# The four pick matrices of a sequence from one VectorE comparison in place of four

## The chip, the cores and the metric

The kernel runs on one core of a Trainium2 chip. The metric is the time of one execution on the device in microseconds (us), as the median of several runs.

## What is computed

A small language-model tower over 16 sequences of 512 tokens with 256 channels, in float32. Each sequence goes through an embedding by hashed bigrams, a normalisation, a convolution with 31 dynamic taps per head and its feed-forward matrix, and then a transformer block that works on the 128 highest-scoring tokens alone:

```
    scores = x @ w_router
    _, idx = jax.lax.top_k(scores, CAP)                 # CAP = 128 (of 1024 positions there, 128 of the 512 here)
    x_sel = jnp.take_along_axis(x, idx[:, :, None], axis=1)
    h = rmsnorm(x_sel, g1)
    ...
    x_proc = x_sel + x_attn + x_ff
    out = x.at[jnp.arange(Bq)[:, None], idx].set(x_proc)
```

The selection isn't done with indices here. Each of a sequence's 512 tokens gets its rank, the number of tokens that score above it. A pick matrix per tile of 128 tokens then holds a 1 where the token's rank equals the column's number, 0 to 127. Multiplied with the tokens it gives the chosen rows, and transposed it puts the results back.

## The kernel before

All five engines run a program of their own, written by hand, and meet at semaphores. The work is a pipeline of five stages over the sequences: in step t, sequence t is in stage 0, t-1 in stage 1 and so on to t-4. Within a step the order on each engine is the order of the calls in its `step` function. Seven steps are written out, eight run in a hardware loop of two steps per turn, and five more are written out. There are thus 16 rounds of selection, one per sequence; a round is the time from one `select` to the next.

A sequence has four tiles (NT = 4) of 128 tokens. What the change and the prediction touch:

- `count_above` (L1005, VectorE) makes `rank`, 128 x 4, from the scores, which come back from memory as a row `sc_row`.
- `product` (L915, VectorE) makes the energies `en` of the next sequence but one. `product(s0, 1)` stands directly ahead of `select`, and its semaphore releases `add_stt` on GpSimd.
- `select` (L1015, VectorE) compares `iota`, 0 to 127 along the row, with the four columns of `rank`: one instruction per tile, 128 x 128 each, into `pick`.
- Behind it on VectorE: `gate` (L1067, L1072), `tap_max` (L923), `rms1` with `squares` (L1021), `product`, and `rms1b` (L1036), which makes `hn`.
- On GpSimd (POOL): `add_stt` (L497), `add_base` (L536), `sub_max` (L505), `rms` (L544), in this order.
- On TensorE (PE): `pick_rows` (L1348), four matmuls of 128 x 256 in float32, two records each, which add up in PSUM; `pick_t_rows` (L1356), four transposes; further back `turn` (L1364), which transposes `hn`.
- ScalarE's `xs_out` carries the chosen rows to SBUF as `xs`, which `squares` reads.

PE waits in `pick_rows` ahead of each of its four matmuls, so tile 0 can start when the first comparison is done. The input tiles `iota`, `rank` and the output `pick` lie in SBUF.

Of the kernel before, what the change touches and what calls it, by code (L numbers as in the profile page):

```python
# [16 lines left out]
def lm_tower_kernel(  # L17
# [27 lines left out]
    ALU = mybir.AluOpType  # L45
# [3 lines left out]
    P = 128  # L49
    NSEQ, L = x.shape  # L50
    NT = L // P
# [14 lines left out]
    CAP = 128  # L66
# [17 lines left out]
    with ctx:  # L84
        def sb(name, shape, dt=f32):
            return ctx.enter_context(nc.sbuf_tensor(name, shape, dt))
# [4 lines left out]
        def sem(name):  # L91
            return ctx.enter_context(nc.semaphore(name))
# [7 lines left out]
        iota = sb("iota", [P, P])  # L100
# [69 lines left out]
        rank = sb("rank", [P, NT])  # L170
        pick = sb("pick", [P, NT, CAP])
# [91 lines left out]
        pick_r = sem("pick_r")  # L263
# [42 lines left out]
        def some(value):  # L306

            return not isinstance(value, int) or value > 0
# [540 lines left out]
        def _(dve):  # L849
            V = nc.vector  # L850
# [145 lines left out]
            def count_above(s, p, j):  # L996

                if j == 0:
                    dve.wait_ge(scrow_in, 16 * s + 16)
                    dve.wait_ge(sc_r, 4 * s + 4)  # L1000
                    if some(4 * s):
                        dve.wait_ge(pick_r, 4 * s)
                if some(4 * s + j):
                    dve.wait_ge(rank_r, 4 * s + j)
                V.scalar_tensor_tensor(junk[:], sc_row[:], sc[p][:, j:j + 1], over[:, j, :],  # L1005
                                       ALU.subtract, ALU.is_gt, accum_out=rank[:, j:j + 1]).then_inc(rank_r, 1)

            def select(s):

                dve.wait_ge(rank_r, 4 * s + 4)  # L1010
                if some(s):
                    dve.wait_ge(xs_ps, s)
                    dve.wait_ge(pickt_ps, s)
                for j in range(NT):
                    V.tensor_scalar(pick[:, j, :], iota[:], rank[:, j:j + 1], None, ALU.is_equal)\  # L1015
                        .then_inc(pick_r, 1)

            def squares(s, src, i):
                if some(s):
                    dve.wait_ge(rr_r[i], s)  # L1020
                V.scalar_tensor_tensor(junk[:, 0:D], src[:], 1.0, src[:], ALU.mult, ALU.mult,  # L1021
                                       accum_out=ss[:, i:i + 1]).then_inc(ss_r[i], 1)
                dve.wait_ge(ss_r[i], s + 1)
                V.tensor_scalar(ms[:, i:i + 1], ss[:, i:i + 1], 1.0 / D, 1e-6, ALU.mult, ALU.add)\
                    .then_inc(ms_r[i], 1)

            def rms1(s):
                dve.wait_ge(xs_r, s + 1)
                dve.wait_ge(pick_r, 4 * s + 4)
                squares(s, xs, 0)  # L1030

            def rms1b(s):
# [53 lines left out]
            def step(t, p, on):  # L1086
# [44 lines left out]
                if on[2]:  # L1131
                    count_above(s2, p2, 0)
                if on[0]:
                    product(s0, 0)
                if on[2]:
                    count_above(s2, p2, 1)
                    count_above(s2, p2, 2)
                    count_above(s2, p2, 3)
                if on[0]:
                    product(s0, 1)  # L1140
                if on[2]:
                    select(s2)
# [4 lines left out]
                if on[2]:  # L1147
                    rms1(s2)
# [99 lines left out]
        def _(pe):  # L1248
# [93 lines left out]
            def pick_rows(s, p):  # L1342

                if some(s):
                    pe.wait_ge(o_r, s)
                for j in range(NT):
                    pe.wait_ge(pick_r, 4 * s + j + 1)
                    m = T.matmul(bb[0][:, 0:D], pick[:, j, :], x2[p][:, j, :], start=(j == 0), stop=(j == NT - 1))  # L1348
                m.then_inc(xs_ps, 1)

            def pick_t_rows(s):
                pe.wait_ge(pick_r, 4 * s + 4)
                if some(s):
                    pe.wait_ge(xat_r, s)
                for j in range(NT):
                    m = T.transpose(bb[1][:, j * P:(j + 1) * P], pick[:, j, :], eye[:])  # L1356
                m.then_inc(pickt_ps, 1)
# [104 lines left out]
            def step(t, p, on):  # L1462
# [39 lines left out]
                if on[3]:  # L1502
                    pick_rows(s3, p3)
                if on[2]:
                    band_t(s2, 7)
                if on[3]:
                    pick_t_rows(s3)
# [129 lines left out]
```

## Time and profile before

| | us |
|---|---|
| median of 3 runs (lowest to highest) | 1025.18 (1021.21 to 1026.15) |
| the profiled execution: time | 1023.53 |
| its span in the trace | 1021.7 |
| PE busy | 831.1 (81%) |
| VectorE (DVE) busy | 673.3 (66%) |
| GpSimd (POOL) busy | 518.6 (51%) |
| ScalarE (ACT) busy | 427.3 (42%) |

The mean granted clock of TensorE is 0.926 of full. Busy shares are means over the whole program; what a wait costs has to be read from a single round.

### The profile page before, as it was taken

How to read it: one execution, taken by the hardware profiler on the slowest of the kernel's cores; microseconds unless marked ns; L12 is line 12 of the kernel's file. 1: busy time of each engine (PE TensorE's matmuls, PEld its weight loads, DVE VectorE, ACT ScalarE, POOL GpSimd, SP SyncE). 2: the span in 40 equal slices, each digit the busy share in tenths (PEclk: the TensorE clock that was granted, in tenths of full speed). 3: DMA queues.
4: the chain of work that ended last, by engine and by line, in shares of the span. 5: the costliest groups of instructions: out<-in, count | busy, mean ns of one | idle time of the engine just before them, and what ended most of it. 6: DMA issues, size and time to landing. Idle time of an engine off the chain costs nothing. (4 is left out here: it accounts for less than half of the span.)

```text
span 1021.7 us, 24268 instructions
## 1 busy us (share of the span) xinstructions
PE 831.1 (81%) x8769; PEld 629.4 (62%) x8769; DVE 673.3 (66%) x1830; ACT 427.3 (42%) x1186; POOL 518.6 (51%) x446
## 2 busy tenths in 40 slices
PE   0447578999999998989797989979899999878675
PEld 0326455777777677667575767757577776666544
DVE  3333768686868687857677667867668787746421
ACT  0123244555555445543444436344454545433230
POOL 6153637565656564727455444756457473714120
PEclk9958799999999999989798998989899999989787
DMA  5245727272737364644427255462536463630000
GB/s 161 80 112 133 186 64 207 45 204 64 200 70 190 81 176 95 173 99 110 123 63 193 54 125 146 102 146 63 152 81 178 92 169 91 163 77 11 22 21 21
DMA packets 90273, 116.05 MB, mean 114 GB/s; under 512 B 9792, under 2 KB 69802, under 8 KB 90154
## 3 DMA queue, kind: packets, MB, share of 16 engines
q1 hardware_dynamic: 88106, 110.25, 41.6%
q0 software_dynamic: 2048, 4.20, 3.1%
q8 instruction: 77, 1.26, 0.6%
q14 instruction: 42, 0.34, 0.1%
HBM read 63.50 MB, written 50.92 MB: 112 GB/s over the span
## 5 line engine op out<-in xcount | busy, mean ns | idle before, releaser
L734 ACT ACTIVATE at<-bb,amax 128x128 f32<-128x128 f32 x256 | 90.4, 365 | 140.2 <-DVE amax L1041 140.2
L497 POOL TENSOR_TENSOR en<-en,stt_b 128x992 f32<-128x992 f32 x32 | 73.1, 2285 | 149.6 <-DVE en L915 149.6
L549 POOL TENSOR_TENSOR at<-at,arec 128x512 f32<-128x512 f32 x64 | 66.6, 1041 | 126.3 <-DVE arec L1046 126.3
L1439 PE MATMUL fb<-h_t,w 128*128 128x128 f32 x768 | 100.2, 287 | 4.3 <-DVE g_t L1072 2.8
L1311 PE MATMUL tb<-eye,rows 128*128 128x128 f32 x512 | 89.4, 301 | 16.8 <-DMA rows<-band_scratch 11.1
L1439 PEld LDWEIGHTS fb<-h_t,w 128*128 128x128 f32 x768 | 96.7, 203 | 6.7 <-DVE g_t L1072 3.2
L639 ACT ACTIVATE cols<-tb 128x512 f32<-128x512 f32 x128 | 76.5, 598 | 51.6 <-PE tb L1311 51.3
L915 DVE SCALAR_TENSOR_TENSOR en<-th,xb 128x496 f32<-128x496 f32 x64 | 42.9, 670 | 79.1 <-ACT th L669 79.1
L1311 PEld LDWEIGHTS tb<-eye,rows 128*128 128x128 f32 x512 | 60.8, 150 | 44.2 <-issue 14.4
L514 POOL TENSOR_TENSOR taps<-en,recs 128x496 f32<-128x496 f32 x64 | 64.1, 1025 | 45.6 <-DVE recs L931 45.6
L1325 PEld LDWEIGHTS cb<-cols,win 128*32 128x32 f32 x4096 | 70.9, 160 | 19.1 <-issue 16.9
L1041 DVE TENSOR_REDUCE amax<-bb 128x4 f32<-128x512 f32 x64 | 44.2, 690 | 55.6 <-PE bb L1395 35.1
L1325 PE MATMUL cb<-cols,win 128*32 128x32 f32 x4096 | 77.9, 230 | 3.3 <-ACT cols L639 3.0
L1395 PE MATMUL bb<-k_m,q_t 64*128 64x512 f32 x128 | 78.5, 696 | 0.0
L505 POOL TENSOR_TENSOR en<-en,mx 128x992 f32<-128x992 f32 x32 | 60.8, 1901 | 33.1 <-DVE mx L923 33.1
L475 POOL DMA_INDIRECT emb<-in_embed,idx_now x64 | 62.3, 973 | 22.3 <-issue 17.1
L1298 PE MATMUL xb<-pe_w,avg_t 64*128 64x248 f32 x512 | 68.1, 388 | 0.0
L1348 PE MATMUL bb<-x,pick 128*128 128x256 f32 x128 | 42.7, 445 | 28.0 <-DVE pick L1015 27.8
L1005 DVE SCALAR_TENSOR_TENSOR junk<-sc_row,sc,over 128x512 f32<-128x512 f32 x64 | 48.0, 750 | 25.5 <-DMA sc_row<-score_scratch 24.3
L1338 PE MATMUL cb<-fc,conv_t 128*128 128x256 f32 x256 | 62.2, 386 | 2.8 <-DVE v L939 2.8
L1407 PE MATMUL bb<-eye,at 128*128 128x128 f32 x256 | 43.2, 295 | 20.8 <-POOL at L549 20.8
L669 ACT ACTIVATE th<-xb 128x496 f32<-128x496 f32 x64 | 37.4, 585 | 50.2 <-PE xb L1298 49.8
(148 smaller groups left out, 1854.3 us busy)
## 6 DMA issues: line engine op xcount, KB each, us to landing
band_scratch<-taps SPq DMA_DIRECT2D x32, 1025.0 KB, 5.8
rows<-band_scratch SPq DMA_DIRECT2D x128, 256.0 KB, 4.5
win<-avg_scratch SPq DMA_DIRECT2D x32, 512.0 KB, 6.6
avg_scratch<-avg_n SPq DMA_DIRECT2D x32, 256.0 KB, 2.8
out<-base SPq DMA_DIRECT2D x32, 256.0 KB
sc_row<-score_scratch SPq DMA_DIRECT2D x16, 256.0 KB, 3.6
w<-in_w_t SPq DMA_DIRECT2D x2, 682.0 KB
emb<-in_embed,idx_now POOLq DMA_INDIRECT x64
```

The costliest lines, as they stand in the source:

```text
L475: G.indirect_dma_start(emb[:, j, :], None, embed, bass.IndirectOffsetOnAxis(ap=idx_now[:, j:j + 1], axis=0))\
L497: G.tensor_tensor(en[:, 2 * b:2 * b + 2, :], en[:, 2 * b:2 * b + 2, :], stt_b[:].unsqueeze(1).to_broadcast([P, 2, H * K]), ALU.add).then_i ...
L514: G.tensor_tensor(taps[:, j, 0:ROW].rearrange("p (h k) -> p h k", k=WIN)[:, :, 0:K], en[:, j, :].rearrange("p (h k) -> p h k", k=K), recs[ ...
L549: G.tensor_tensor(at[:, g % 2, :, :], at[:, g % 2, :, :], arec[:, 4 * g:4 * g + 4].unsqueeze(2).to_broadcast([P, 4, P]), ALU.mult)\
L639: A.activation(dst, src, ACT.Copy if not kw else ACT.Identity, **kw).then_inc(name, 1)
L734: A.activation(at[:, g % 2, c, :], bb[0][:, c * P:(c + 1) * P], ACT.Exp, bias=amax[:, 4 * g + c:4 * g + c + 1], accum_out=asum[:, 4 * g + ...
L1298: m = T.matmul(xb[:, r, 0:4 * HC * K].rearrange("p (i a x) -> p i a x", i=2, a=2)[:, :, a, :], avg_t[64 * r:64 * r + 64, a, j * P:(j + 1) ...
L1311: m = T.transpose(tb[:, c * P:(c + 1) * P], rows[:, n // 2, (4 * (n % 2) + c) * P:(4 * (n % 2) + c + 1) * P], eye[:])
L1325: m = T.matmul(cb[32 * c:32 * c + 32, 0, (2 * (j % 2) + a) * P + q * BL:(2 * (j % 2) + a) * P + (q + 1) * BL], win_rows[:, j * QB + q, :, ...
L1338: m = T.matmul(cb[:, 1, i * D:(i + 1) * D], conv_t[:, i, a, :], fc[:, a, :], start=(a == 0), stop=(a == 1))
L1395: T.matmul(bb[0][:], q_t[64 * r:64 * r + 64, a, :], k_m[64 * r:64 * r + 64, a, :, :].rearrange("p u k -> p (u k)"), start=False, stop=True ...
L1439: m = T.matmul(fb[:, (w * FR + c) * P:(w * FR + c + 1) * P], (w1, w2)[w][:, k, f * P:(f + 1) * P], h2_t[:, k, :], start=(k == 0), stop=(k ...
```

## The change

One tensor_tensor comparison writes all four pick matrices. `iota` is repeated over the tiles, and each rank is repeated along its row of 128. The semaphore `pick_r` counts one per sequence in place of four, and the waits on it follow. TensorE waits once, ahead of the first matmul of `pick_rows`.

```diff
@@ select
-                for j in range(NT):
-                    V.tensor_scalar(pick[:, j, :], iota[:], rank[:, j:j + 1], None, ALU.is_equal)\
-                        .then_inc(pick_r, 1)
+                V.tensor_tensor(pick[:], iota[:].unsqueeze(1).to_broadcast([P, NT, CAP]),
+                                rank[:].unsqueeze(2).to_broadcast([P, NT, CAP]), ALU.is_equal).then_inc(pick_r, 1)
@@ pick_rows
+                pe.wait_ge(pick_r, s + 1)
                 for j in range(NT):
-                    pe.wait_ge(pick_r, 4 * s + j + 1)
                     m = T.matmul(bb[0][:, 0:D], pick[:, j, :], x2[p][:, j, :], start=(j == 0), stop=(j == NT - 1))
@@ count_above, rms1, pick_t_rows
-                    if some(4 * s):
-                        dve.wait_ge(pick_r, 4 * s)
+                    if some(s):
+                        dve.wait_ge(pick_r, s)
...
-                dve.wait_ge(pick_r, 4 * s + 4)
+                dve.wait_ge(pick_r, s + 1)
...
-                pe.wait_ge(pick_r, 4 * s + 4)
+                pe.wait_ge(pick_r, s + 1)
```

No engine's instructions change places; VectorE has three fewer per round. On TensorE the waits move. There the program of before reads, at the second round (tb takes the transposed rows of the convolution, bb the chosen rows):

```order
L1311 MATMUL tb<-eye,rows 128x128 [waits cols_r,row_in1]
L1311 MATMUL tb<-eye,rows 128x128 x3
L1348 MATMUL bb<-x_1,pick 128x256 [waits pick_r,o_r]
L1348 MATMUL bb<-x_1,pick 128x256 [waits pick_r] x3
L1311 MATMUL tb<-eye,rows 128x128 [waits cols_r]
L1311 MATMUL tb<-eye,rows 128x128 x3
L1356 MATMUL bb<-eye,pick 128x128 [waits xat_r,pick_r]
```

At the same place on TensorE the changed program reads:

```order
L1310 MATMUL tb<-eye,rows 128x128 [waits cols_r,row_in1]
L1310 MATMUL tb<-eye,rows 128x128 x3
L1347 MATMUL bb<-x_1,pick 128x256 [waits pick_r,o_r]
L1347 MATMUL bb<-x_1,pick 128x256 x3
L1310 MATMUL tb<-eye,rows 128x128 [waits cols_r]
L1310 MATMUL tb<-eye,rows 128x128 x3
L1355 MATMUL bb<-eye,pick 128x128 [waits xat_r,pick_r]
```

The three matmuls behind the first no longer wait, and the first one waits for the whole of `pick`.

## Rows read from the trace of the kernel before

**Rows 1.** Waits: engine, line, waited for: us in total, times, longest us

```profile
PE bb L1348 <- DVE pick L1015: 27.8, 27, 1.5
...
PE bb L1392 <- issue: 12.8, 3, 4.5
...
DVE amax L1041 <- issue: 20.2, 3, 7.7
```

**Rows 2.** Stretches from one select to another: us, busy us per engine, PEclk, DMA

```profile
243.00:294.80 51.80, 48.23 (x550) 36.98 (x550) 40.87 (x114) 26.52 (x74) 31.54 (x27) 1.00 0.53 133
...
346.70:400.40 53.70, 50.03 (x552) 38.21 (x550) 41.04 (x114) 26.43 (x74) 31.63 (x27) 0.97 0.53 129
...
519.10:578.60 59.50, 52.20 (x551) 39.47 (x550) 42.70 (x114) 26.53 (x74) 31.56 (x27) 0.91 0.47 117
...
638.70:697.40 58.70, 51.14 (x550) 39.02 (x549) 41.32 (x113) 26.63 (x74) 31.61 (x27) 0.94 0.48 118
```

The busy columns are PE, PE's weight loads, VectorE, ScalarE and GpSimd.

**Rows 3.** Timeline of VectorE, round of 243 and next select: start, us, instruction

```profile
242.99 3.96 DVE L1015 TENSOR_SCALAR pick<-iota,rank 128x128 f32<-128x128 f32 x4
...
247.65 1.18 DVE L923 TENSOR_REDUCE mx<-en 128x32 f32<-128x992 f32 x1
248.74 0.42 DVE L1021 SCALAR_TENSOR_TENSOR junk<-xs 128x256 f32<-128x256 f32 x1
...
251.43 0.49 DVE L1036 TENSOR_SCALAR hn<-bb,rr 128x256 f32<-128x256 f32 x1
...
294.78 2.52 DVE L1015 TENSOR_SCALAR pick<-iota,rank 128x128 f32<-128x128 f32 x2
```

**Rows 4.** Groups of VectorE: count, busy us, mean ns, idle before

```profile
L1015 DVE TENSOR_SCALAR pick<-iota,rank 128x128 f32<-128x128 f32 x64 | 57.2, 955 | 0.1
```

**Rows 5.** Timeline of VectorE and PE, late round of 913

```profile
913.38 0.88 DVE L1015 TENSOR_SCALAR pick<-iota,rank 128x128 f32<-128x128 f32 x4
...
916.45 1.89 PE L1348 MATMUL bb<-x,pick 128*128 128x256 f32 x8
```

**Rows 6.** Timeline of GpSimd, round of 243

```profile
243.15 2.27 POOL L497 TENSOR_TENSOR en<-en,stt_b 128x992 f32<-128x992 f32 x1 [6.98 <-DVE en L915]
245.38 1.29 POOL L536 TENSOR_TENSOR base<-v,x 128x512 f32<-128x512 f32 x1
248.90 1.97 POOL L505 TENSOR_TENSOR en<-en,mx 128x992 f32<-128x992 f32 x1 [2.23 <-DVE mx L923]
```

**Rows 7.** Timeline of PE, round of 243

```profile
243.41 0.67 PE L1348 MATMUL bb<-x,pick 128*128 128x256 f32 x2
245.55 0.70 PE L1348 MATMUL bb<-x,pick 128*128 128x256 f32 x2 [1.47 <-DVE pick L1015]
246.81 1.13 PE L1348 MATMUL bb<-x,pick 128*128 128x256 f32 x4 [0.55 <-DVE pick L1015]
...
254.11 0.44 PE L1364 MATMUL bb<-eye,hn 128*128 128x128 f32 x2
```

**Rows 8.** Groups of VectorE, forms near the new instruction's

```profile
L1005 DVE SCALAR_TENSOR_TENSOR junk<-sc_row,sc,over 128x512 f32<-128x512 f32 x64 | 48.0, 750 | 25.5 <-DMA sc_row<-score_scratch 24.3
...
L1083 DVE TENSOR_TENSOR base<-fb,base 128x512 f32<-128x512 f32 x32 | 21.4, 670 | 3.0 <-PE fb L1458 3.0
...
L1225 DVE TENSOR_TENSOR pe_w<-pe_row,mask 128x124 f32<-128x124 f32 x2 | 0.6, 286 | 0.1
...
L1222 DVE TENSOR_TENSOR mask<-head_mask 128x4 f32<-128x4 f32 x1 | 0.2, 161 | 0.0
```

**Rows 9.** Timeline of GpSimd and VectorE, round of 519

```profile
525.07 1.86 POOL L505 TENSOR_TENSOR en<-en,mx 128x992 f32<-128x992 f32 x1 [2.23 <-DVE mx L923]
...
525.51 1.71 DVE L1021 SCALAR_TENSOR_TENSOR junk<-xs 128x256 f32<-128x256 f32 x1 [0.51 <-ACT xs L639]
```

**Rows 10.** Stretches behind two of the waits, columns as in rows 2

```profile
351.00:356.00 5.00, 5.00 (x25) 3.83 (x24) 2.13 (x6) 2.07 (x5) 3.33 (x3) 0.66 0.00 0
521.00:524.00 3.00, 2.22 (x5) 1.32 (x6) 2.96 (x6) 0.00 (x0) 1.84 (x2) 0.63 0.00 0
```

## The prediction, made before the changed kernel ran

> **What bounds the kernel now.** I read the list of waits first, for what TensorE's matmuls wait on. The largest entry of [rows 1] is VectorE's `pick`: 27.8 us over 27 waits. Then I cut the span into rounds, from one `select` to the next, in the table of stretches. A round of the written-out steps takes 51.8 us, of which PE is busy 48.2 [rows 2], so PE sets the pace: it has 3.6 us of idle time, and 1.47 + 0.55 = 2.0 of it stands at `pick_rows` [rows 7]. A round in the loop takes 58.7 us and more. There each engine also has stretches that wait for nothing the profile shows, for instance 4.5 us of PE at L1392 and 7.7 us of VectorE at L1041 [rows 1].
>
> Then I read one round as a timeline. VectorE starts the four comparisons at 242.99 and they take 3.96 us [rows 3]. The group over all 64 has a mean of 955 ns [rows 4], but where GpSimd rests, four of them take 0.88 us [rows 5]. Since 14 x 3.96 + 2 x 0.88 = 57.2, the busy time of the group, 14 rounds run slow and the last two fast. GpSimd's timeline says why: `add_stt` runs from 243.15 to 245.42 and `add_base` from 245.38 to 246.67 [rows 6], both released before or during the comparisons. The first comparison gets through, and TensorE starts on it at 243.41. The second ends when `add_stt` does (PE goes on at 245.55) and the third when `add_base` does (PE goes on at 246.81) [rows 7]. So it isn't the comparing that costs 4 us; it is two comparisons that stand behind GpSimd. PE ends `pick_rows` at 246.81 + 1.13 = 247.94, that is 4.95 us after VectorE began.
>
> **What the change costs, part by part.** Call VectorE's start of `select` t.
>
> The new instruction. One tensor_tensor over 512 elements, both inputs in SBUF, `rank` repeated along the inner dimension. The setup has the same form: 124 elements, one input repeated outside and one inside, 286 ns, and a plain one of 4 elements takes 161 ns [rows 8]. That is 125 ns for 120 elements, 1.04 each, so 512 take 161 + 508 x 1.04 = 0.69 us. The plain 512 form with one input in PSUM takes 0.67, and the three-operand one with inputs in SBUF 0.75 [rows 8]. I take 0.69; the range is 0.67 to 0.75.
>
> Does it stand behind GpSimd as the comparisons did? It starts at t, and `add_stt` starts 0.16 us later, since both are released by `product(1)` (242.99 and 243.15) [rows 3, 6]. Two inputs in SBUF don't exempt it: in one round `squares`, with two SBUF inputs of 256 elements, started at 525.51 inside GpSimd's `sub_max` (525.07 to 526.93) and took 1.71 us [rows 9]. But in the round of 243 it started at 248.74, again 0.16 before `sub_max` at 248.90, and took 0.42 us; there GpSimd took 1.97 in place of 1.86 [rows 3, 6, 9]. Whoever comes first passes whole and the other waits. With the same lead of 0.16, the one comparison passes whole.
>
> So for TensorE: now 4.95 us from t to the end of `pick_rows`. After: 0.69 for the comparison, 0.05 to the first matmul (the first two comparisons are through at 242.99 + 2.52 = 245.51, by the pair in [rows 3], and PE goes on at 245.55), and 1.89 for eight matmul records without a stop, as in the late round where all picks were ready [rows 5]. That is 2.63, so **2.32 us less in each of 14 rounds, 32.5 us**. TensorE loses the head start on tile 0 (before it began at t + 0.42, now at t + 0.74); this 0.3 is in the sum. In the last two rounds nothing changes: PE comes to `pick_rows` 3 us after the picks (913.38 and 916.45) [rows 5]. The three semaphore steps less per round I cost at nothing: they lie inside the instructions' own times above.
>
> The clock. In 4 of the 14 rounds the granted clock falls from 2.4 to 1.2 GHz within 2 us behind these waits of PE: the mean is 0.66 of full in 351 to 356 and 0.63 in 521 to 524 [rows 10]. Such a round is longer than its neighbour: 53.7 against 51.8, and 59.5 against 58.7 [rows 2]: 1.9 and 0.8 us, mean 1.35. PE stood idle for 2.0 us just before each; after the change only about 0.3 us (from t + 0.42, where it begins now, to t + 0.74) is left. I count 4 x 1.35 = **5.4 us** as gained; both ends stay, 0 and 7.6.
>
> GpSimd. `add_stt` now waits for the comparison, as `sub_max` waited for `squares`. There it ended 1.71 us after `squares` did, which is 0.15 less than its own 1.86. Likewise `add_stt` ends 2.27 - 0.15 = 2.12 after t + 0.69, at t + 2.81 in place of t + 2.43: 0.38 later. Behind it is `add_base`, 0.38 later too, with nobody at its heels until `residual`. VectorE's `tap_max` needs `add_stt`. Before, it started at t + 4.66, since the comparisons stood in its way [rows 3]; now at about t + 2.9. So this chain gets 1.7 us earlier even so. `squares` ran at t + 5.75 and now follows `tap_max` at about t + 4.1, since PE has its rows done at t + 2.63. `sub_max` and then `rms` follow at GpSimd (`rms` was directly behind it before too), and `hn` ends at about t + 7.5 in place of t + 8.92 [rows 3].
>
> What is late next. TensorE wants `hn` for its transposes at 254.11, t + 11.12, and would now want it at t + 8.80 [rows 7]. It is ready at t + 7.5, so 1.3 us of cover is left (2.2 before). VectorE is busy less than PE and gets 3.3 us of air. The scores' transfer hangs on VectorE's own score, which shifts with the rest. I find no wait that takes the place of the one removed.
>
> The sum: 32.5 + 5.4 = 38 us off the profiled execution of 1023.5, so 985.6. The median of the runs is 1025.2, 1.6 above it; I forecast **987 us**.
>
> **The rivals.**
>
> *The loop gives nothing back.* Six of the 14 rounds (400 to 756) hold the unexplained stretches of 4 to 8 us. They look like a time from the engine's arrival (PE three times between 4.1 and 4.5, together 12.8 [rows 1]), and then they shift with it. If they ended at a moment set elsewhere, these six rounds would keep their length: 8 x 2.32 + 2.7 = 21 us are left, **1004 us**. The same number covers any other wait that eats 40% of the gain, such as the 1.3 us at `hn` going. For it speaks that the stretches differ from engine to engine. Chance 0.17.
>
> *The comparison loses to GpSimd once.* If the new instruction must reach both inputs later than a one-input comparison does, `add_stt` passes first and the comparison runs at t + 0.16 + 2.27 + 0.55 = t + 2.98. Then PE is done at 2.98 + 0.05 + 1.89 = 4.92, the 4.95 of before: no change, **1025 us**. The `squares` of [rows 3] with its lead of 0.16 speaks against it. The Trainium skill's page "SBUF — State Buffer", section "Who interferes with whom", has it that a VectorE instruction with two SBUF inputs contends with GpSimd's reads and that issue order decides who blocks. By that rule the comparison could be the loser only where GpSimd is issued first; this case's trace agrees with it in both orders (1.71 and 0.42 us). Chance 0.06.
>
> *It loses twice: slower.* If `add_base` also goes ahead of it, as it went ahead of the third comparison, it ends at t + 2.98 + 1.29 = t + 4.27 and PE at t + 6.21. That is 1.26 later than now, 14 x 1.26 = 18 us, **1043 us**. It decides from the point where the comparison ends later than t + 3.01. Against it speaks that GpSimd would have to win twice although VectorE stands ready. Chance 0.03.
>
> *The repeated input reads slowly.* `rank` is read with step 0. The setup's instruction has that too and costs 1.04 ns per element, but its runs are 31 long, not 128. If it cost up to half as much again, the comparison takes 0.95, and 14 x 0.26 = 3.6 us are lost: **991 us**. The Trainium skill's page "Vector Engine (DVE) Microarchitecture Reference", section "Measured stream behaviour on trn2", gives 1.73 ns per column where one source hops at every element; an estimate from it is 0.16 + 512 x 1.73 = 1.05 us for the comparison, which would make the time 992. Chance 0.08.
>
> *Only the clock differs.* The drops stay or move elsewhere: 32.5 alone, **992.7 us**. This lies within the forecast's own range.
>
> **How the numbers follow.** Forecast 0.66, own range 979 to 995 (the low end: 4 x 1.9 for the clock, and the other stops of PE shorter by some 5 us over the kernel). Loop 0.17, slow reading 0.08, lost once 0.06, lost twice 0.03. The range 978 to 1005 holds the first three, 0.9 by these numbers, of which I trust about 0.8. No change is what lies within 0.5%, about what a measurement of this kernel can tell. Faster: 0.66 + 0.17 + 0.08 = 0.91; same 0.05; slower 0.04.
>
> **What the changed profile would show.** The comparison: 16 instructions near 690 ns, the longest under 0.8. `add_stt` in every round about 0.3 to 0.4 longer than 2.27, and `tap_max` near t + 2.9. The wait of PE at `pick_rows` down from 27.8 us to about 5, `pick_rows` as eight records in 1.9 us. Written-out rounds near 49.5 us in place of 51.8, loop rounds near 56.4. No fall of the clock behind `pick_rows`. I am wrong if the comparison's mean is well over 0.8 us (then it stands behind GpSimd), or if it is 0.7 and the rounds still take 51.8 (then another wait has come up, which the list of waits will name), or if loop rounds keep 58.7.

## The result, and the profile after

The changed kernel takes 979.6 us (median of 6 runs, 977.0 to 984.0) against 1025.7 of the kernel before in the same comparison: a ratio of 0.955, 95% interval 0.952 to 0.958. The forecast was 987, range 978 to 1005. The gain is 46 us where 38 were forecast. The profiled execution took 978.2 us with a span of 976.4. Ratios compare fast executions alone: one of the six of the version without the loop (below) took 1073.6 us at a mean granted clock of 0.74 and isn't counted.

The groups of VectorE (columns as in [rows 4]) have the new instruction as

```profile
L1014 DVE TENSOR_TENSOR pick<-iota,rank 128x512 f32<-128x512 f32 x16 | 11.0, 685 | 0.1
```

so 11.0 us in place of 57.2 [rows 4], and none of the 16 is slow: shortest, median and longest are 682, 684 and 692 ns.

The waits that answer to [rows 1]:

```profile
DVE mx L923 <- POOL en L497: 26.0, 17, 2.4
...
PE bb L1394 <- issue: 15.0, 5, 4.9
...
DVE amax L1040 <- issue: 11.5, 3, 4.0
...
PE bb L1347 <- DVE pick L1014: 5.9, 14, 0.6
```

TensorE's wait for the picks went from 27.8 to 5.9 us. VectorE now waits for `add_stt` ahead of `tap_max`, 26.0 us in sum, in time that it has to spare. The third row was not forecast: VectorE's unexplained stretches at L1040 (L1041 before), one at each of the loop's three turns back to its start, are 11.5 us in sum in place of 20.2. From here on, "VectorE's stretches" are these three.

The round that answers to [rows 3, 6, 7], in the timeline of VectorE, GpSimd and TensorE (t = 240.16):

```profile
240.16 0.69 DVE L1014 TENSOR_TENSOR pick<-iota,rank 128x512 f32<-128x512 f32 x1
240.33 2.67 POOL L497 TENSOR_TENSOR en<-en,stt_b 128x992 f32<-128x992 f32 x1 [6.98 <-DVE en L915]
...
241.00 1.97 PE L1347 MATMUL bb<-x,pick 128*128 128x256 f32 x8 [0.35 <-DVE pick L1014]
...
242.96 1.30 POOL L536 TENSOR_TENSOR base<-v,x 128x512 f32<-128x512 f32 x1
243.03 1.19 DVE L923 TENSOR_REDUCE mx<-en 128x32 f32<-128x992 f32 x1 [1.39 <-POOL en L497]
...
244.13 0.41 DVE L1020 SCALAR_TENSOR_TENSOR junk<-xs 128x256 f32<-128x256 f32 x1
...
246.82 0.48 DVE L1035 TENSOR_SCALAR hn<-bb,rr 128x256 f32<-128x256 f32 x1 [0.50 <-POOL rr L544]
...
249.14 0.44 PE L1363 MATMUL bb<-eye,hn 128*128 128x128 f32 x2
```

The comparison goes first, and it is now `add_stt` that stands behind it: 2.67 us in place of 2.27. TensorE ends `pick_rows` at 242.97, t + 2.81, where it was t + 4.95. The stretches from select to select (columns as in [rows 2]), one written out and two in the loop:

```profile
190.50:240.20 49.70, 47.49 (x548) 37.15 (x550) 37.83 (x111) 26.54 (x74) 31.98 (x27) 1.00 0.55 139
...
501.00:557.20 56.20, 49.46 (x548) 38.68 (x549) 38.13 (x110) 26.66 (x74) 32.04 (x27) 0.94 0.49 123
557.20:611.10 53.90, 50.14 (x548) 38.75 (x549) 37.88 (x110) 26.67 (x74) 32.01 (x27) 0.94 0.52 129
```

A written-out round went from 51.8 to 49.7 us. The six loop rounds went from 355 us in sum to 330, by 4.2 each, about twice as much. And in two stretches behind the waits, the clock stays up, where [rows 10] had 0.66 and 0.63:

```profile
243.00:248.00 5.00, 5.00 (x38) 3.59 (x36) 2.83 (x6) 3.08 (x5) 4.96 (x5) 1.00 0.00 0
501.90:504.90 3.00, 3.00 (x20) 2.56 (x22) 1.57 (x3) 0.61 (x3) 3.00 (x2) 1.00 0.00 0
```

Two questions are left. Is it the meeting with GpSimd that made the four comparisons slow, and not their number or their form? And why did the loop rounds gain twice as much?

### The profile page after: what moved, and what is told of

It is laid out like the page before. It is cut to its first block and busy times, and to the rows that moved or that the text cites. A ratio compares the mean times of both kernels' runs of the same rounds, so it can differ in the third digit from the quotient of the medians.

```text
span 976.4 us, 24192 instructions
## 1 busy us (share of the span) xinstructions
PE 812.0 (83%) x8741; PEld 626.7 (64%) x8769; DVE 624.0 (64%) x1782; ACT 428.2 (44%) x1186; POOL 524.8 (54%) x446
## 5 line engine op out<-in xcount | busy, mean ns | idle before, releaser
L497 POOL TENSOR_TENSOR en<-en,stt_b 128x992 f32<-128x992 f32 x32 | 78.6, 2457 | 139.2 <-DVE en L915 139.1
L639 ACT ACTIVATE cols<-tb 128x512 f32<-128x512 f32 x128 | 76.5, 598 | 49.1 <-PE tb L1310 48.9
L1324 PEld LDWEIGHTS cb<-cols,win 128*32 128x32 f32 x4096 | 70.8, 159 | 18.6 <-issue 16.3
L1040 DVE TENSOR_REDUCE amax<-bb 128x4 f32<-128x512 f32 x64 | 44.1, 689 | 47.7 <-PE bb L1394 36.0
L475 POOL DMA_INDIRECT emb<-in_embed,idx_now x64 | 62.4, 975 | 22.3 <-issue 17.1
L639 ACT ACTIVATE at_t<-bb 128x512 f32<-128x512 f32 x64 | 38.7, 604 | 45.3 <-PE bb L1406 45.2
```

The costliest lines, as they stand in the source:

```text
L475: G.indirect_dma_start(emb[:, j, :], None, embed, bass.IndirectOffsetOnAxis(ap=idx_now[:, j:j + 1], axis=0))\
L497: G.tensor_tensor(en[:, 2 * b:2 * b + 2, :], en[:, 2 * b:2 * b + 2, :], stt_b[:].unsqueeze(1).to_broadcast([P, 2, H * K]), ALU.add).then_i ...
L639: A.activation(dst, src, ACT.Copy if not kw else ACT.Identity, **kw).then_inc(name, 1)
L1324: m = T.matmul(cb[32 * c:32 * c + 32, 0, (2 * (j % 2) + a) * P + q * BL:(2 * (j % 2) + a) * P + (q + 1) * BL], win_rows[:, j * QB + q, :, ...
```

## The experiments

All times are medians, and each is compared with runs of the kernel before on the same chip (1023.8 to 1025.3).

### Is it the order against GpSimd?

**The four comparisons kept, GpSimd made to wait.** In GpSimd's step:

```diff
                 if on[1]:
+                    if on[3]:
+                        gp.wait_ge(pick_r, 4 * s3 + 4)
                     add_stt(s1, 0)
```

> The kernel before, with its four comparisons, but GpSimd's add_stt starts only when all four are done. Theory A (the four comparisons were slow because two of them stood behind GpSimd): each group takes 0.88 us in all 16 rounds, as in the late rounds of before, TensorE goes through pick_rows without a stop from t + 0.42 to about t + 2.3 (2.6 us less than before in 14 rounds, 37 us), with the clock drops gone 5.4 more: about 983 us. VectorE's unexplained stretch at the loop's turn (three times 6.8 us on average before, 3.8 after) tells the second question: if it depends on the number of VectorE's instructions in the loop, it stays near 6.8 here and the time is 983; if it shrinks with the rest, 974. Rival B (the four instructions themselves, their count and semaphores, cost the time): the groups stay near 4 us and the time stays at 1025 or above.

Measured: 982.5 us, ratio 0.959 (0.957 to 0.962). A single wait on another engine, with nothing changed on VectorE or TensorE, brings nearly the whole gain. Timeline of VectorE, TensorE and GpSimd in one round of it:

```profile
238.98 0.87 DVE L1017 TENSOR_SCALAR pick<-iota,rank 128x128 f32<-128x128 f32 x4
...
239.41 1.97 PE L1350 MATMUL bb<-x,pick 128*128 128x256 f32 x8
...
239.93 2.29 POOL L497 TENSOR_TENSOR en<-en,stt_b 128x992 f32<-128x992 f32 x1 [7.76 <-DVE pick L1017]
```

The four take 0.87 us, and TensorE starts at t + 0.43 and never stops. Written-out rounds take 49.2 us, 0.4 less than with one comparison, since TensorE has its head start on tile 0 again. VectorE's stretches in the loop stay at 20.7 us. Theory A holds, rival B falls: the same four instructions with the same semaphores are slow or fast by whether GpSimd works beside them.

**The same four comparisons, ahead of the instruction that releases GpSimd.** In VectorE's step:

```diff
+                if on[2]:
+                    select(s2)
                 if on[0]:
                     product(s0, 1)
-                if on[2]:
-                    select(s2)
```

> The kernel before with one change of order: the four comparisons stand ahead of product(s0, 1), the instruction that releases add_stt. Theory A: GpSimd idles then, so each group takes 0.88 us; VectorE waited 0.59 us at that place anyway, so product(1) comes some 0.3 us later, and TensorE finds its picks ready: 974 us, or 983 if VectorE's stretch at the loop's turn stays at 6.8 us. Rival: product(1) decides the round by way of add_stt, tap_max and sub_max; then the 0.3 us per round comes on top, 5 us more. If four instructions were the cost in themselves: 1025.

Measured: 979.5 us (0.953 to 0.958), between the two numbers; VectorE's stretches are 18.6 us, so the 983 of the second case is the one to compare with. The groups take 0.87 to 0.88 us, and `add_stt` starts behind them:

```profile
241.32 0.88 DVE L1015 TENSOR_SCALAR pick<-iota,rank 128x128 f32<-128x128 f32 x4
...
242.85 2.29 POOL L497 TENSOR_TENSOR en<-en,stt_b 128x992 f32<-128x992 f32 x1 [7.20 <-DVE en L915]
```

Changing the order of two calls gives as much as the change did, although its stretches in the loop are 7 us longer than those of the changed kernel. That `product(1)` comes later costs nothing that can be seen: written-out rounds take 49 to 50 us.

**Four comparisons with two SBUF inputs each, at the old place.**

```diff
-                    V.tensor_scalar(pick[:, j, :], iota[:], rank[:, j:j + 1], None, ALU.is_equal)\
+                    V.tensor_tensor(pick[:, j, :], iota[:], rank[:, j:j + 1].to_broadcast([P, CAP]), ALU.is_equal)\
```

> The kernel before, each of its four comparisons written as a tensor_tensor with iota and the repeated rank, both in SBUF, at the old place. Theory A (the order against GpSimd decides, not the form): the first passes, the second stands behind add_stt and the third behind add_base, the group takes 4.0 to 4.4 us as before, and the time is 1025 to 1030. Rival (the change gained because a two-input comparison doesn't meet GpSimd): the group takes 4 x 0.22 to 4 x 0.29, about 1.1 us, and the time is near 985.

Measured: 1031.0 us, ratio 1.006 (1.003 to 1.010). One group of it on VectorE, and TensorE's records there:

```profile
247.70 4.08 DVE L1015 TENSOR_TENSOR pick<-iota,rank 128x128 f32<-128x128 f32 x4
250.33 0.70 PE L1348 MATMUL bb<-x,pick 128*128 128x256 f32 x2 [1.53 <-DVE pick L1015]
251.63 1.13 PE L1348 MATMUL bb<-x,pick 128*128 128x256 f32 x4 [0.60 <-DVE pick L1015]
```

The same picture as [rows 3, 7], 0.12 us longer. The time is 6.9 us above its own comparison: 14 x 0.12 are 1.7 of them, and in the profiled execution the clock fell behind `pick_rows` in 7 of 14 rounds in place of 4, which at 1.6 us each (below) is 4.8. So the tensor_tensor form with its two SBUF inputs is no remedy. It helps only because there is one instruction, and it starts before GpSimd does.

**The one comparison made to lose.** In the changed kernel, `select` waits for `add_stt`:

```diff
                 dve.wait_ge(rank_r, 4 * s + 4)
+                if late:
+                    dve.wait_ge(sttadd_r, 2 * (s + 2) + 1)
```

> The changed kernel, but the one comparison waits until GpSimd's add_stt is done, which is the prediction's rival of a comparison that loses. If it is then also behind add_base, which starts at once: it ends near t + 4.3, TensorE ends pick_rows at t + 6.2, 3.6 us later than in the changed kernel in 14 rounds, 50 us: 1030 us, slower than before or the same. If it gets in between the two: it ends near t + 3.0, pick_rows at t + 4.9, 2.3 us later in 14 rounds, 32 us: 1012 us. If the comparison's place doesn't matter to TensorE: 980.

Measured: 1058.3 us, ratio 1.032 (1.030 to 1.035), 28 us above the highest expectation. Timeline of GpSimd, VectorE and TensorE (t would be 250.35):

```profile
250.51 2.27 POOL L497 TENSOR_TENSOR en<-en,stt_b 128x992 f32<-128x992 f32 x1 [6.98 <-DVE en L915]
252.74 1.27 POOL L536 TENSOR_TENSOR base<-v,x 128x512 f32<-128x512 f32 x1
252.87 1.68 DVE L1016 TENSOR_TENSOR pick<-iota,rank 128x512 f32<-128x512 f32 x1 [2.44 <-POOL en L497]
...
254.69 2.83 PE L1349 MATMUL bb<-x,pick 128*128 128x256 f32 x8 [3.87 <-DVE pick L1016]
```

The comparison loses to `add_base` as well and ends at t + 4.20, as expected. What the expectation left out is the clock. `pick_rows` takes 2.83 us in place of 1.97, and in the stretch around it PEclk is down:

```profile
253.00:258.00 5.00, 3.31 (x12) 2.77 (x13) 3.42 (x5) 0.38 (x1) 2.49 (x2) 0.76 0.00 0
```

The clock falls to its lower level (1.2 GHz) for 3.4 us or more in all 14 rounds, inside the 3.9 us of idle TensorE or right behind them; with 2.0 us of idle time it fell in 4 of 14 rounds, with 0.4 us in none. A written-out round takes 54.9 us in place of 49.7, 5.2 more: 3.6 for the delay, as expected, and 1.6 for the fall. 5.2 x 14 = 73 of the 79 us. VectorE's stretches are 14.0 us here, so they account for 2.5 more.

### Why did the loop rounds gain twice as much?

**Three fillers, so that VectorE has as many instructions as before.** In the changed kernel behind `select(s2)`:

```diff
+                    if some(3 * s2):
+                        dve.wait_ge(pad_r, 3 * s2)
+                    for i in range(3):
+                        V.memset(pad[:, i:i + 1], 0.0).then_inc(pad_r, 1)
```

> The changed kernel with three memsets of one column (some 62 ns each, by the setup's rows) behind each comparison, so that VectorE has as many instructions per round as before. Theory A1: VectorE's stretch at the loop's turn depends on how many instructions the loop holds: it goes back from 3.8 to about 6.8 us, three times, and the time from 980 to about 989. Rival: the stretch shrank for another reason (when the engine arrives, or the waits between the comparisons): it stays at 3.8 and the time is 980 to 982, since the fillers lie in VectorE's slack.

Measured: 988.5 us, ratio 0.964 (0.961 to 0.967). The waits of VectorE and TensorE:

```profile
PE bb L1397 <- ACT at L736: 21.7, 9, 6.3
...
DVE amax L1042 <- issue: 19.6, 3, 7.5
```

The stretches are back (11.5 us in the changed kernel), and TensorE's wait behind them too (13.6 us in the changed kernel, 22.3 before). That wait stands in `attend`, the attention scores: TensorE waits there for ScalarE's exponentials, and these wait for `amax`, the maximum that VectorE takes right behind its stretch. Written-out rounds stay at 49.6 to 50.0. The extra gain of the loop rounds has thus nothing to do with GpSimd, as the first experiment had shown from the other side: there GpSimd was out of the way and the stretches stayed.

**One, six and twelve fillers.** The same edit with 1, 6 and 12.

> As the run with three fillers, with one memset behind each comparison (two more instructions per turn of the loop than the changed kernel). With none VectorE's three stretches at the turn were 11.5 us in sum, with three 19.6. If they grow by the instruction, here 14 and the time 982; if there is a step somewhere, either 11.5 (980) or 19.6 (988).

> Six memsets behind each comparison. If the stretches grow by the instruction, 28 us in sum and 997; if there is a step between none and three and then a level, 20 and 988.

> Twelve memsets behind each comparison, 0.75 us that VectorE has to spare before add_stt is done. If the stretches grow by the instruction, 44 us in sum and 1013; if there is a level behind the step, 20 and 988; with a second step, something between.

| fillers per round | VectorE's three stretches, us | PE's wait for ScalarE at `attend`, us | time, us |
|---|---|---|---|
| 0 (changed kernel) | 11.5 | 13.6 | 979.6 |
| 1 | 12.2 | 14.3 | 981.7 |
| 3 | 19.6 | 21.7 | 988.5 |
| 6 | none | 6.5 | 967.2 |
| 12 | 11.7 | 13.8 | 981.9 |

With one filler the time fits, but the stretch hardly grew; with six and twelve every number I had written down missed. My theory that the stretch grows with the number of instructions falls. In the table the mean of the three is near 0, 3.9 or 6.5 us, and goes up and down as the code gets longer. The levels aren't sharp: single stretches run from 3.5 to 4.6 us and from 5.9 to 7.7, and those of the comparison behind `add_stt` are 4.8, 5.8 and 3.5. With six useless instructions per round the kernel is 12 us faster than without. The queues of the profile hold one more trace of it (packets, MB, share); the kernel with six fillers first, the changed kernel second:

```profile
q14 instruction: 27, 0.22, 0.1%
```

```profile
q14 instruction: 42, 0.34, 0.1%
```

15 packets of instructions fewer, 5 for each turn of the loop at which the stretch is gone. The records of the single packets in the traces say more. In the five runs with long stretches (before, `add_stt` made to wait, four ahead of `product`, four with two inputs, three fillers) two packets of q14 start inside each of the 15 stretches. In the five with short ones (the changed kernel, behind `add_stt`, one ahead of `product`, one filler, twelve fillers) it is one packet in each of the 15. With six fillers no packet of q14 starts between 436 and 762 us, over all three turns. So at the turn VectorE waits until its instructions are loaded again, for none, one or two packets. The change took away three instructions per round and happened to move it from two to one, from 6.7 to 3.8 us on average. What decides the number isn't shown: the fillers change the length of the loop's code and the place where it lies together, and no run moves one without the other. The Trainium skill's page "Runtime: NRT & Kernel Launch", section "Instruction fetch mechanics", says that a taken branch whose target is outside of the two pages of instructions held forces a fetch before execution goes on. The packets inside the stretches agree with that; which page held what, no run here shows.

**No loop at all.** All 20 steps written out:

```diff
-    first = STAGES + 1 + STAGES % 2
-    for t in range(first):
-        at(t)
-    with eng.Fori(first // 2, (n - 2) // 2) as k:
...
-    for t in range(n - 1, n + STAGES - 1):
+    for t in range(n + STAGES - 1):
         at(t)
```

With the changed kernel:

> The changed kernel with all 20 steps written out and no hardware loop. If the unexplained stretches (PE 4.8 us and VectorE 3.8 us, three times each) belong to the loop's turn, all rounds take the 49.7 us of the written-out ones; the six loop rounds took 330 us together, so 32 us are gained: 948. If they come from the length of the program, they come back in other places: 980 or above.

With the kernel before:

> The kernel before, four comparisons, with all steps written out. It takes the loop's part out of the change. Theory A: the change is worth 32.5 us of TensorE's time in 14 rounds and some 5 of the clock, wherever the rounds stand: the written-out kernel with one comparison took 947, so this one takes 985, with rounds of 51.8 to 53.7 us. If the change's gain was the loop's for the greater part: under 970.

Measured: 947.1 us (ratio 0.924, 0.922 to 0.926) and 981.9 us (ratio 0.959, 0.956 to 0.962). Neither has a stretch left at these places. Without the loop the change is worth 34.8 us by the medians; that is its part at `pick_rows`, clean of the loop. All middle rounds of the first take 49.6 to 49.9 us. Those of the second take 51.8 or 53.4 us, the latter where the clock falls at `pick_rows`. Here is one such place in it, the stretch of 198.2 to 203.0:

```profile
198.20:203.00 4.80, 4.55 (x22) 3.55 (x22) 4.46 (x8) 1.47 (x3) 2.01 (x3) 0.64 0.00 0
```

So a fall of the clock costs 1.6 us and the wait itself 2.2. The clock fell so in 6 of the 14 rounds of this execution, behind the same 2.0 us of idle TensorE that brought 4 falls in the kernel before. The number of falls thus changes from run to run, and with it the time by some us.

### Both remedies together

**The one comparison ahead of `product(s0, 1)`**, the edit of the four-comparison run made to the changed kernel:

> The changed kernel with its one comparison ahead of product(s0, 1): both remedies together. If VectorE's stretch at the loop's turn hangs on its number of instructions, it is as in the changed kernel (11.5 us over three, against 18.6 with four comparisons at this place), and the time is some 7 us under the four comparisons' 979.5: 972. TensorE no longer waits 0.35 to 0.45 us per round for the picks. If the stretch is the same as with four: 979.

Measured: 972.0 us, ratio 0.949 (0.947 to 0.951), with stretches of 12.1 us. As expected, with TensorE's matmuls no longer waiting for the picks.

**The same without the loop:**

> One comparison ahead of product(s0, 1) and all steps written out: the fastest version that the runs so far point to. Without the loop VectorE's number of instructions no longer matters, so only TensorE's 0.4 us per round at the picks is gained over the version without the loop: 5 us less than that, 943. If the stretches stay, as the version without the loop.

Measured: 938.3 us, ratio 0.917 (0.915 to 0.919), 4.7 us better than expected and the fastest version of this study. Rounds take 49.1 us in place of 49.6.

## Why the prediction was right, and where it missed

- *The comparison costs 0.69 us*: 0.685, and the slow reading of a repeated input, a rival, did not come: the plain form of 512 elements takes 0.670 [rows 8].
- *It passes ahead of GpSimd*: in all 14 rounds in which `add_stt` follows, with a lead of 0.16 to 0.17 us. `add_stt` takes 2.67 us where 2.65 followed from the sum. The rival that loses once or twice was not met; made to happen, it lost twice and cost 79 us. The rival's own number was 56 above the forecast (1043 against 987); what it left out is the clock, 14 falls of 1.6 us, or 22.
- *TensorE ends pick_rows at t + 2.63*: t + 2.81. It starts at 0.84 and not 0.74, and the eight records take 1.97 and not 1.89. A round gained 2.1 to 2.2 us in place of 2.32, about 30 us in 14 rounds and not 32.5.
- *The clock, 5.4 us from four rounds*: all four falls behind `pick_rows` are gone, and the two versions without the loop put 1.6 us on each, 6.4 in sum, where I took 1.35. That it was four is partly luck: another execution with the same waits had six.
- *Nothing is late next*: `tap_max` starts at t + 2.87 (2.9 forecast), `hn` ends at t + 7.14 (7.5), and TensorE comes for it at t + 8.98 (8.80).
- *The loop's stretches keep their length and move with the engine*: this step failed. Loop rounds were forecast at 56.4 us and took 55.0 on average. TensorE's own stretches grew a little (4.1 to 4.5 us before, 4.8 to 4.9 after, 1.7 in sum), but VectorE's fell from 6.7 to 3.8 us, three times, 8.7 us in sum. The rival put these rounds' gain at nothing; it went the other way. I had read the stretch as a fixed time from the engine's arrival, when it is the loading of instructions at the turn, and the change shortens the code; the three fillers, which undo that alone, bring the long stretches back.

The sum by the measured terms: 30 + 6.4 + 8.7 = 45 of the 46 us; TensorE's 1.7 us and what else changed in the loop rounds aren't in it. The three fillers check the last term: with stretches of 19.6 us again the time is 988.5, close to the 987 of the forecast, which had them unchanged. So what the change does at `pick_rows` was sized well, and the result came out at the low end of the range by the term that was missing. The runs without the loop check the first two terms together: 36.4 against 34.8 us by the medians. The two profiled executions are 37.8 apart, with six falls of the clock in place of four, which is 3.2 us more than the sum counts.

## What to carry to other kernels

When a group of equal short instructions has a mean far above its median (955 against 282 ns here), look at what GpSimd starts in that moment: the cure may be the order of two calls, which did as much here as the rewriting of the instruction. Here one instruction that started 0.16 us ahead of GpSimd's passed whole in all 14 rounds, and four small ones let GpSimd in between them. And in a kernel with a hardware loop, a change of some us should be compared with the loop written out or the code's length varied, because three instructions more or less moved this one by 9 us and six by 12.

## What the hardware showed that I had not expected

- At the loop's turn VectorE stood for none, one or two packets of instructions: not at all with 6 fillers, about 3.9 us with 0, 1 or 12, about 6.5 us with 3.
- The hardware loop cost 32.5 us of the changed kernel (979.6 with it, 947.1 without) and 42 of the kernel before (1023.8 and 981.9).
- Idle time of TensorE costs more than its length. With 3.9 us of it at the picks the clock went to its lower level in all 14 rounds, with 2.0 us in 4 of 14 (6 of 14 without the loop), mostly for 3.4 us, and a fall cost 1.6 us on top of the wait.
